# A two-layer recurrence and mixture-of-experts kernel: software pipeline one turn deeper in both stages, 39 and 45 slots

**Profiler page.** How to read it: one execution, slowest core, us unless ns; L and a number is a source line. 1 busy time by engine, 2 the same in 40 slices (tenths; PEclk the granted TensorE clock), 3 DMA queues, 4 the chain that set the end, 5 groups by cost and what they waited for, 6 DMA issues and landing times.

```text
span 1408.8 us, 21470 instructions
## 1 busy us (share of the span) xinstructions
PE 1089.2 (77%) x6029; PEld 987.2 (70%) x6030; DVE 881.8 (63%) x1051; ACT 519.3 (37%) x775; POOL 591.3 (42%) x412
## 2 busy tenths in 40 slices
PE   0078878878969898878825989997869798999761
PEld 0077877768858788767715879896858787998750
DVE  7979697984647756676763867665744534223551
ACT  3133333331144433444342434322124534334551
POOL 6746355540017656656551433210023444344442
PEclk9999888989989999989956999998989999999975
DMA  6301111111266543474646111111066867445873
GB/s 207 117 30 38 46 45 38 33 44 38 79 243 140 128 80 69 75 187 88 175 60 205 45 38 46 38 38 38 29 253 164 232 148 194 74 76 136 233 202 45
DMA packets 50292, 147.77 MB, mean 105 GB/s; under 512 B 7313, under 2 KB 7313, under 8 KB 50193
## 3 DMA queue, kind: packets, MB, share of 16 engines
q0 software_dynamic: 21824, 53.49, 19.5%
q1 hardware_dynamic: 28368, 93.19, 19.4%
HBM read 106.54 MB, written 40.11 MB: 104 GB/s over the span
## 4 chain that ended last, share of the span: by engine, by line
PE 48%; DVE 28%; issue 10%; DMA 5%; ACT 4%; DVEq 3%; ACTq 2%; POOL 0%; SPq 0%; POOLq 0%
PE h L1115 10%; PE h L1116 9%; PE h L1117 9%; DVE rec L713 6%; DVE bwd L701 5%; PE Y L1135 4%; PE Y L1131 4%; PE Y L1132 4%; DVE fwd L700 3%; DMA out_x<-yb,slot_i 3%; DVE w_lo L751 2%; DVE rec L711 2%; PE LG L1103 2%; PE GT L1123 2%; PE XT L1146 2%
## 5 line engine op out<-in xcount | busy, mean ns | idle before, releaser
L1115 PE MATMUL h<-w_hi,xTh 128*128 128x352 f32 x1112 | 393.7, 354 | 70.7 <-DVE w_lo L765 32.7
L1116 PE MATMUL h<-w_lo,xTh 128*128 128x352 f32 x1112 | 379.6, 341 | 0.0
L1117 PE MATMUL h<-w_hi,xTl 128*128 128x352 f32 x1112 | 378.2, 340 | 0.0
L1115 PEld LDWEIGHTS h<-w_hi,xTh 128*128 128x128 f32 x1112 | 228.4, 205 | 82.7 <-issue 71.1
L1116 PEld LDWEIGHTS h<-w_lo,xTh 128*128 128x128 f32 x1112 | 228.2, 205 | 0.0
L1117 PEld LDWEIGHTS h<-w_hi,xTl 128*128 128x128 f32 x1112 | 226.7, 204 | 0.0
L399 POOL DMA_INDIRECT bTs<-base_d,slot_i x86 | 110.3, 1283 | 205.7 <-DVE slot_i L940 177.4
L772 DVE TENSOR_TENSOR g<-g,h 128x352 f32<-128x352 f32 x150 | 78.0, 520 | 184.7 <-PE h L1117 174.7
L746 DVE TENSOR_TENSOR gTl<-GT,gTh 128x384 fp32r<-128x384 f32 x150 | 83.3, 556 | 159.5 <-ACT gTh L492 158.5
L409 POOL DMA_INDIRECT out_x<-yb,slot_i x46 | 88.2, 1918 | 205.1 <-ACT yb L510 165.8
L1131 PE MATMUL Y<-w_hi,gTh 128*128 128x512 f32 x417 | 170.8, 409 | 4.2 <-ACT gTh L492 3.6
(11 more groups left out here) (163 smaller groups left out, 1666.9 us busy)
## 6 DMA issues: line engine op xcount, KB each, us to landing
xacc_raw<-in_wts SPq DMA_DIRECT2D x60, 704.0 KB, 5.3
xacc_raw<-in_wts SPq DMA_DIRECT2D x30, 768.0 KB, 6.0
kb<-in_kt POOLq DMA_DIRECT2D x32, 256.0 KB, 3.1
base_d<-yb SPq DMA_DIRECT2D x32, 256.0 KB, 2.0
xacc_raw<-in_x SPq DMA_DIRECT2D x16, 256.0 KB, 6.5
x_d<-xacc_raw SPq DMA_DIRECT2D x16, 256.0 KB, 2.0
xacc_raw<-x_d SPq DMA_DIRECT2D x16, 256.0 KB, 9.5
out_x<-xacc_raw SPq DMA_DIRECT2D x16, 256.0 KB, 2.0
```

The lines of the kernel that those rows point to most:

```text
L1115: nc.tensor.matmul(ps_[par][:, 0:F], hi, w_hi[:, at:at + F], start=(c == 0), stop=False)
L1116: nc.tensor.matmul(ps_[par][:, 0:F], hi, w_lo[:, at:at + F], start=False, stop=False)
L1117: last = nc.tensor.matmul(ps_[par][:, 0:F], lo, w_hi[:, at:at + F], start=False, stop=(c == C - 1))
```

**Old kernel.**

- time, median of 3 runs: 1415.5 us (1411.14 to 1416.61)
- the profiled execution: its own time: 1410.57 us
- its span: 1408.8 us
- TensorE matmuls busy: 1089.2 us (77%)
- VectorE busy: 881.8 us (63%)
- GpSimd busy: 591.3 us (42%)
- ScalarE busy: 519.3 us (37%)
- mean granted TensorE clock: 0.908
- share of the chain that ended last: PE 48%, DVE 28%, issue 10%, DMA 5%

**Computes.**

```python
# the recurrence (first and second layer)
def step(carry, x):
    a, b = carry
    ekv_t, ek_t = x
    a = a * decay + ekv_t
    b = b * decay + ek_t
    return ((a, b), (a, b))
...
num = nf + nb - ekv + euk * vf
den = df + db - ek + euk
base = jax.nn.sigmoid(r) * (num / jnp.maximum(den, 1e-08))
out = base * (0.8 + 0.2 * tf)
# the feed-forward part
h1 = jnp.einsum('td,edh->eth', X, W1)
h3 = jnp.einsum('td,edh->eth', X, W3)
y = jnp.einsum('eth,ehd->etd', jax.nn.silu(h1) * h3, W2)
out = jnp.einsum('etd,te->td', y, gate_full)      # gate_full: weights of the 2 chosen experts, else 0
...
out = out + shared
```

**Modification.** The shared stage now has the up projection of turn h + 2 between the transpose of g(h) and the down projection of h. In a slot s TensorE does the transpose of g(s), the up projection of s + 2, the transpose of the gathered x of s + 3, and the down projection of s. ScalarE and VectorE are ordered anew to match; the up pieces of a new expert's weights are split in slot s for s + 2, with semaphores of their own (`up_hi`, `up_lo`, `down_hi`, `down_lo`), and the gathers are issued six slots ahead, not four. The recurrences stand at other points of the turns: in the first layer's turns, four are spread over four points each and the next eight over six points each, three points per turn; in the second layer's, two points per turn. The up pieces of the first expert are split two turns before the end of the shared stage. The number of slots is 39 and 45 instead of 40 and 46.

```diff
-SLOTS = tuple(N * K // P + e for e in EXPERTS)
+SLOTS = tuple((N * K + (P - 1) * e) // P for e in EXPERTS)
...
+        finish_in = {t: 2 * t - 3 for t in range(2, NT - 2)} | {NT - 2: HALVES - 8, NT - 1: HALVES - 8}
+        split_in = {t: 2 * t - 3 for t in range(2, NT)}
+        through = {h: [] for h in range(-1, HALVES)}
+        through[-1] = [("x", t) for t in range(4)] + [("fin", 0)]
+        through[0].append(("fin", 1))
+        for t in range(2, NT):
+            through[finish_in[t]].append(("fin", t))
+        for t in range(4, NT):
+            through[2 * (t - 4)].append(("x", t))
...
+        FOUR, SIX = ((1, 2), (3, 4), (5,), (6, 7)), ((1,), (2,), (3,), (4,), (5,), (6, 7))
+        points = [{}, {}]
+        for i in range(C):
+            for j, some in enumerate(FOUR):
+                points[0][divmod(len(FOUR) * i + j, 3)] = (C + i, some)
+        for i in range(2 * C):
+            for j, some in enumerate(SIX):
+                points[0][divmod(16 + len(SIX) * i + j, 3)] = (2 * C + i, some)
+        for i in range(LATE):
+            for j, some in enumerate(SIX):
+                points[1][divmod(len(SIX) * i + j, 2)] = (NW - LATE + i, some)
+        def turn_parts(l, h, point):
+
+            return points[l].get((h, point), (0, ()))
 
...
                 load_ahead(l, 0, UP_PIECES)
-                with sp.Fori(0, NS - 1) as s:
+                load_ahead(l, 1, UP_PIECES)
+                with sp.Fori(0, NS - 2) as s:
+                    load_ahead(l, s + 2, UP_PIECES)
                     load_ahead(l, s, DOWN_PIECES)
-                    load_ahead(l, s + 1, UP_PIECES)
-                load_ahead(l, NS - 1, DOWN_PIECES)
+                for s in range(NS - 2, NS):
+                    load_ahead(l, s, DOWN_PIECES)
...
+                def slot(s, par, silu_of=True, x_of=True, first=False):
+                    here = changed(s)
+                    if silu_of:
+                        ahead = changed(s + 2)
+                    split_g(s + u0)
+                    if silu_of:
+                        split_w(l, s + 2, UP_PIECES, ahead)
+                    split_w(l, s, DOWN_PIECES, here)
+                    if x_of:
+                        split_slot(l, s + 3, 1 - par)
+                    if silu_of:
+                        silu(s + (u0 + 2), par)
+                    copy_y(l, s, par, first)
+
...
-                def slot(s, par, up=True, ahead=True, first=False):
-                    here = changed(s)
-                    if up:
-                        next_one = changed(s + 1)
-                    split_g(s + u0)
-                    split_w(l, s, DOWN_PIECES, here)
-                    if up:
-                        silu(s + (u0 + 1), 1 - par)
-                        split_w(l, s + 1, UP_PIECES[:1], next_one)
-                    if ahead:
-                        split_slot(l, s + 2, par)
-                    if up:
-                        split_w(l, s + 1, UP_PIECES[1:], next_one)
-                    copy_y(l, s, par, first)
-
...
-                def wkv_turn(b, turn):
...
-                def batch(b):
...
+                def turn(h):
+                    if h + 1 < HALVES:
+                        gate(h + (U[l] + 1), (h + 1) % 2)
+                    if h > 0 and h % 2 == 0:
+                        add_shared(l, h // 2 - 1)
+                    wkv_point(h, 0)
+                    for t in range(2, NT):
+                        if finish_in[t] == h:
+                            finish(l, t)
+                    split_g(h + U[l])
+                    wkv_point(h, 1)
+                    for t in range(2, NT):
+                        if split_in[t] == h:
+                            split_tile(l, t)
+                    wkv_point(h, 2)
...
+                    if k == 6:
+                        for m in range(2 * NP, 2 * NP + UPP):
+                            static_lo(W[l] + m)
+                        know_slots(l)
...
-                def slot(s, par, n=None, q=None, first=False, mid=(), end=()):
-                    here, next_one = changed(s), changed(s + 1)
+                split_slot(l, 2, 0)
+                for s in range(2):
+                    split_w(l, s, UP_PIECES, changed(s))
+
+                def slot(s, par, n=None, q=None, w_par=0, mid=(), end=(), gate_of=True, up_of=True, x_of=True):
+                    here = changed(s)
+                    if up_of:
+                        ahead = changed(s + 2)
+                    if gate_of:
+                        gate(s + (u0 + 1), 1 - par)
+                    for part in mid:
+                        wkv_part(n, w_par, q, part)
                     split_g(s + u0)
+                    if up_of:
+                        split_w(l, s + 2, UP_PIECES, ahead)
                     split_w(l, s, DOWN_PIECES, here)
-                    for part in mid:
-                        wkv_part(n, first, q, part)
-                    gate(s + (u0 + 1), 1 - par)
-                    split_w(l, s + 1, UP_PIECES[:1], next_one)
-                    if not (isinstance(s, int) and s + 2 >= NS):
-                        split_slot(l, s + 2, par)
-                    split_w(l, s + 1, UP_PIECES[1:], next_one)
+                    if x_of:
+                        split_slot(l, s + 3, 1 - par)
                     for part in end:
-                        wkv_part(n, first, q, part)
-
-                split_w(l, 0, UP_PIECES, changed(0))
+                        wkv_part(n, w_par, q, part)
+
...
+                def shared_up(h):
+                    if h % 2 == 0:
+                        pe.wait_ge(x_lo, h // 2 + (V[l] + 1))
+                    up(h % 2, h // 2 % 2, h % 2)
+
+                def turn(h):
+                    transpose_g(h + U[l], h % 2)
+                    if h + 2 < HALVES:
+                        shared_up(h + 2)
...
+                    weights(2 * NP)
+                    pe.wait_ge(gT_hi, h + (U[l] + 1))
+                    down(h + U[l], h % 2, h % 2 == 0, h % 2 == 1)
+                    for kind, t in through[h]:
+                        part(l, kind, t)
 
...
                         with pe.Else():
+                            pe.wait_ge(h3_ps, s + u0)
                             pe.sem_inc(h1_ps, 1)
                             pe.sem_inc(h3_ps, 1)
 
...
-                def slot(s, k, ahead=True, first=False):
+                def slot(s, k, up_of=True, x_of=True, first=False):
 
                     par = k % 2
                     code = load(DOWNCODE, s)
-                    if ahead:
+                    if up_of:
                         ahead_code = load(UPCODE, s + 2)
-                        transpose_slot(l, s + 2, (k + 2) % AHEAD_X)
+                    transpose_g(s + u0, par)
+                    if up_of:
+                        slot_up(s + 2, par, ahead_code)
+                    if x_of:
+                        transpose_slot(l, s + 3, (k + 3) % AHEAD_X)
                     if first:
                         pe.wait_ge(y_added, NT * (l + 1) + 1)
                     else:
                         pe.wait_ge(y_copied, s + SLOTS[0] * l)
                     pe.wait_ge(gT_hi, s + (u0 + 1))
...
-                    if not (isinstance(s, int) and s == NS - 1):
-                        transpose_g(s + (u0 + 1), 1 - par)
-                    if ahead:
-                        slot_up(s + 2, par, ahead_code)
-
+
```

More of the change, by code:

```diff
@@ L291, in _ @@
                         sp.dma_start(d[N:N + P, :], zrow[:, :]).then_inc(spare_zero, 16)
[L292 to L306, removed]
+                for h in range(-1, HALVES):
+                    for kind, t in through[h]:
+                        if kind == "fin":
+                            store_base(l, t, use_of[kind, t])
+                    if h > 0 and h % 2 == 0:
+                        store_acc(l, h // 2 - 1)
+                    if h == HALVES - 5:
+                        sp.wait_ge(routed, l + 1)
+                        first = sp.value_load(chosen[0:1, 0:1], min_val=0, max_val=E - 1)
+                        for p in range(NP):
+                            sp.wait_ge(dw_lo, W[l] + NP + p + 1)
+                            load_w(l, first, p, dw_in)
+                store_acc(l, NT - 1)
                 second = sp.value_load(chosen[0:1, 1:2], min_val=0, max_val=E - 1)
@@ L437, in _ @@
                 if l == 0:
-                    for n in range(NW - sum(LATE), NW):
+                    for n in range(NW - LATE, NW):
                         products(n, n % 2, load=n + 2 < NW)
@@ L570, in _ @@
                         static_hi(W[l] + m)
-                def batch(b):
[L573 to L595, removed]
+                silu(U[l] + 1, 1)
+                def turn(h):
[4 more added lines that the diff above has]
+                    if h + 2 < HALVES:
+                        silu(h + (U[l] + 2), h % 2)
+                    for kind, t in through[h]:
+                        part(l, kind, t)
+                    for point in range(3):
```

(135 more changed lines are left out.)

230 lines of the change are left out of this document (81 added, 149 removed).

**Outcome.** New time over old: 0.9452, so faster.

The changed kernel takes 1338.07 us, median of 4 runs (1333.62 to 1340.74), against 1416.05 us for the kernel before (4 runs, 1411.14 to 1417.35). The ratio is 0.9452, 95% interval 0.9415 to 0.9489: 78 us, 5.5% faster. The forecast was 1340 us. The profiled execution took 1336.06 us, its span is 1334.2 us.

A forecast was written before the change was run, and what follows sets the result against it. TensorE does the bulk of the work but waits for short round trips through ScalarE and VectorE. 85 + 15 + 11 - 30 - 5 = 76 us off 1415.5 gave 1339; predicted 1340 us, range 1300 to 1388.

The forecast's parts named there:

- The three waits: TensorE's waits for g (61.4 us), w_lo (32.7) and xTl (29.6): 85 of these 124 us would go.
- The clock: TensorE's busy share contains matmuls at the lower clock; fewer pauses should return some 15 us.
- The first shared stage: First layer: VectorE must do the same recurrences in 21 turns, not 24; the stage loses 30 us of the gain.
- Weights ahead of the down projection: More splits of weights stand ahead of the down projection in ScalarE's order, costing perhaps 5 us.
- The slot counts: One slot less at each layer's end, where scatters run one behind the other: 2 x 5.4 = 11 us gained.
- The way to the other side: First layer: recurrence before g's split and late weights hold down projections 0.5 us each, 36 us: 1440 us; slower 0.07.

**Why the forecast was close, and where its terms were not.**

The kernel went from 1416.05 to 1338.07 us, ratio 0.9452. The main cause is the depth of the pipeline: with one more up projection of the next turns between the transpose of g and the down projection, TensorE stops less, and what it does runs more often at the higher clock. With the shared turns alone put back to one turn deep the kernel loses 34 us; with the slots' order, their split of weights and their gathers alone put back it loses 24 us; with 40 and 46 slots alone it loses 18 us. The three sum to 76 us, against 78 us measured for the whole. Each of the three is known to 6 or 7 us only, so that the sum agrees so well is in part chance.

- **The three waits.** The forecast took 85 of the 124 us of TensorE's waits for g, for w_lo (the low part of new weights) and for xTl (the low part of a gathered x) as gained. The wait for g (61.4 us) vanished and that for w_lo fell from 32.7 to 13.6 us, but the one for xTl grew from 29.6 to 43.0 us. The three fell by 67 us, and longer waits for gTl (the low part of g) and for the xTl of the shared tiles took back 34 us of that. Waits that the forecast did not name went too, 11.5 us of them at the router's matmuls for a finished tile. All idle time of TensorE fell by 47.6 us, and in the two layers' turns and filled slots by 41.4 us. The term of 85 us was too large by itself; less the 30 us that the forecast took off it for the first shared stage and the 5 us for the weights it stood at 50 us, near what was found.
- **The clock.** The forecast gave 15 us for fewer pauses. In the two layers' turns and filled slots busy time fell by 21.5 us with the same matmuls; in the second layer's turns the granted clock rose from 0.94 to 0.97 and busy time fell by 8.3 us. The length of each of these four stages times the share of the clock that was not granted (0.10, 0.06, 0.06 and 0.05 before, 0.09, 0.06, 0.03 and 0.05 after) sums to 83 us before and 68 us after. So up to about 15 us of the 21.5 us are the clock, an estimate from these rows, and the term was sized well; the rest was not taken apart. After a pause of 3.68 us the matmuls of the up projection start 0.29 us apart, at a granted clock of 0.50, against 0.16 us at 1.00 in the stretch before it, which are 1.2 and 2.4 GHz. The Trainium skill, "TensorE: Matmul & The Clock Gate", section "Part 1: The HAM clock gate", says that this gate knows just these two states and follows how busy TensorE has been; the trace agrees.
- **The first shared stage.** The forecast said that it would lose most of its share, since VectorE must do the same recurrences in 21 turns instead of 24. That VectorE sets the pace is shown: 22.6 us of scans added there cost 24 us. But the stage still gained 19.4 us in the traces, 15 us if the spread between executions is allowed for, and TensorE's idle time in it fell from 47 to 37 us, its busy time by 9 us. The traces show where. The 21st down projection ends at 285.9 us before and at 291.3 us after, that is 207.1 and 213.2 us from the stage's first up projection, of which one more up projection, some 4 us, is work done ahead. So in the turns that hold the recurrences nothing was gained, as the forecast feared. The last eleven turns fell from 106.6 to 81.1 us. With the new points of the recurrences kept and the turns one deep the two parts take 220.5 and 88.8 us: the points alone, by which VectorE is done with the recurrences three turns earlier, cost 13 us in the first part and give 18 us in the second, and the depth takes 7 to 8 us off each. The deduction of 30 us was mis-sized: the denser work on VectorE was charged, and what it gives back in the turns behind it was put at nothing.
- **The second shared stage.** The forecast had no term of its own for it, and the wait for g is only 4.7 us there. It gained 18.8 us and was the largest thing missed. With the turn one deep again it takes 278.3 us, as before (276.4 us). Of the gain 8.3 us are busy time, at a clock of 0.97 against 0.94, and 10.5 us are idle time, above all short waits that went: the 4.7 us for g, 2.9 us for a finished tile, 2.6 us for a tile's xTl. The wait for gTl stayed, 8.6 us before and 9.3 us after, of which 8.1 us stand behind routing on VectorE.
- **Weights ahead of the down projection.** The forecast feared 5 us on ScalarE. The price came at another place, as waits for the gathered x behind the splits, 13 us more than before. With the x moved ahead of one of the three pieces those waits fell to 28.2 us and the time stayed at 1337.96 us, so they were not a price that could simply be had back. Why the time stayed is not shown.
- **The slot counts.** The forecast gave 2 x 5.4 = 11 us. Undone alone it is 14.4 us in the two stretches behind the last filled slot, and 18 us in the ratio. With its uncertainty the second is 11 to 25 us. The mechanism is right: one scatter more stands at the end of each layer. The size was taken some 3 us too small by the traces, and what the rest is, beside the two scatters of 5.5 us, stays open. The first layer still runs 4 slots without a token and the second 5, one scatter of some 5.5 us each. The Trainium skill, "DMA: Bandwidth & Descriptors", section "Anatomy of one DMA — SWDGE (gpsimd) path", gives about 2.0 us plus bytes over 436 GB/s for a transfer issued by GpSimd, which by estimate is 2.6 us for 256 KB. The last two scatters with addition, 128 rows of 2 KB each, take 4.60 and 4.84 us here, so the measurement decides.
- **The way to the other side.** The forecast feared that the recurrence ahead of the split of g would hold the down projections by 0.5 us in each of 71 turns and slots, for 1440 us. The down projections of the first layer do wait longer for gTl, 21.7 us in 10 places against 2.3 us before. Nine of the ten stand behind scans or other work of a recurrence on VectorE, one behind routing. But that is less than the 36 us feared, and it came with 61.4 us of waits for g gone. The 31.0 us of the whole span also hold 9.3 us of the second layer.

So the total was right partly by luck: the waits were taken too large and the slot counts too small, the second layer's turns were left out, and the first layer's were charged too much.

**What to carry to other kernels.**

Price a deeper pipeline by the waits that it removes and then look, stage by stage, at which engine is next: where VectorE sets the pace, the turns that hold its work gained nothing on balance, and the gain came in the turns behind them. Add the clock: here 21.5 us of the gain were shorter busy time of the same matmuls, and a list of waits does not show it. Empty work at the end of a serial chain is paid in full, so count it (here 4 and 5 empty slots of 5.5 us are still there).

**What the runs showed of the hardware.**

In the changed kernel's first shared stage the scans on VectorE take from 1.19 to 2.4 us for the same shape, the backward ones either 1.19 to 1.20 us or 2.2 to 2.3 us. The long backward ones overlap with products of two tensors on GpSimd. One recurrence in the timeline:

```profile
239.92 1.22 DVE L732 TENSOR_TENSOR_SCAN fwd<-dec,ek 128x512 f32<-128x512 f32 x1
240.97 1.27 POOL L396 TENSOR_TENSOR ekv<-ek,kb 128x512 f32<-128x512 f32 x1
241.05 2.26 DVE L733 TENSOR_TENSOR_SCAN bwd<-dec,ek 128x512 f32<-128x512 f32 x1
242.19 2.18 POOL L398 TENSOR_TENSOR eukv<-euk,kb 128x512 f32<-128x512 f32 x1
...
248.01 1.19 DVE L733 TENSOR_TENSOR_SCAN bwd<-dec,ekv 128x512 f32<-128x512 f32 x1
```

The backward scan that runs while GpSimd forms ekv and eukv takes 2.26 us; the one with GpSimd at rest takes 1.19 us. The ends show more than the lengths: the product ekv ends at 242.24 us, the scan at 243.31 us, 1.07 us later, and the next product at 244.37 us, 1.06 us behind the scan. So the two look as if they took turns: each waits for the other's end and then needs about 1.07 us more. Where a scan comes first it keeps its 1.19 us, and the product and the split behind it are long:

```profile
172.36 2.30 POOL L396 TENSOR_TENSOR ekv<-ek,kb 128x512 f32<-128x512 f32 x1
172.40 1.19 DVE L733 TENSOR_TENSOR_SCAN bwd<-dec,ek 128x512 f32<-128x512 f32 x1
173.62 1.58 DVE L762 TENSOR_TENSOR xTl<-bTs,xTh 128x512 fp32r<-128x512 f32 x1
```

In this stage ten of the twelve backward scans over ek are long by about 1 us, and seven of the 16 splits of a tile's x take 1.57 or 1.58 us, where eight others take 0.68 or 0.69 us. TensorE waits 14.6 us behind these seven, of its 19.1 us for a tile's x. The kernel before had nine such long splits and waited 5.0 us for all tiles, so their place in VectorE's order counts as much as their length. No run here moved the products away, so that they are the cause is read from the order of the ends and not tested. The Trainium skill, "GPSIMD Engine Reference", section "8. Key points", says that GpSimd shares its SBUF interfaces with VectorE and that VectorE's instructions with two SBUF inputs contend with it; the trace agrees.
